# One position in GpSimd's order of the expert stage: the scatter of an expert stands behind a later gather

### Which function is being tuned?

```python
xe = jnp.zeros((E, C, H), x.dtype).at[flat_e, pos].set(x_rep, mode='drop')   # E = 64, C = 256, H = 512
gu = jnp.einsum('ech,ehf->ecf', xe, gate_up_proj)
g, u = jnp.split(gu, 2, axis=-1)
h = jax.nn.silu(g) * u
ye = jnp.einsum('eci,eih->ech', h, down_proj)                                # I = 192
...
y = jnp.sum(y_flat.reshape(-1, K, H) * topw.reshape(-1, K)[..., None], axis=1)
```

### What was edited?

In GpSimd's program the scatter of an expert runs five steps behind the gathers instead of four. After the scatter of expert j comes the gather of expert j+6 instead of j+5; the first scatter stands behind the gather of expert 5 instead of expert 4, and six scatters instead of five remain behind the last gather. No other engine's program, no buffer and no wait is changed.

```diff
-                pipeline(pool, [(0, gather), (4, scatter)], E, 6)
+                pipeline(pool, [(0, gather), (5, scatter)], E, 6)
```

### What did one profiled run look like?

One profiled execution on the slowest core, in us unless ns is written; L12 is line 12 of the kernel. 1 busy time (PEld: TensorE's weight loads), 2 busy tenths in 40 slices (PEclk: granted clock), 3 DMA queues, 4 the chain that ended last, 5 costly groups with the idle time before them and its releaser, 6 DMA issues. The chain is left out here.

```text
span 2764.0 us, 42240 instructions
## 1 busy us (share of the span) xinstructions
PE 2458.4 (89%) x16082; PEld 1264.2 (46%) x16082; DVE 1742.6 (63%) x2574; ACT 1190.4 (43%) x1549; POOL 1642.8 (59%) x711
## 2 busy tenths in 40 slices
PE   8899999999999999867699999999595788888888
PEld 3344444444444444335577777777352222222244
DVE  5767677766776777149555444444266877777457
ACT  1105555555555555624133333333221465556633
POOL 1006999988988989831256656565136376458633
PEclk9999999999999999989699999999797999999998
DMA  6523435343543343553399999999711000000032
GB/s 224 192 58 82 93 83 124 82 96 83 125 107 87 85 92 66 115 170 124 114 254 255 244 242 248 239 252 246 209 68 39 16 9 19 11 13 5 9 111 84
DMA packets 160680, 330.08 MB, mean 119 GB/s; under 512 B 19728, under 2 KB 72592, under 8 KB 151056
## 3 DMA queue, kind: packets, MB, share of 16 engines
q0 software_dynamic: 39696, 145.77, 24.7%
q1 hardware_dynamic: 120832, 182.17, 20.3%
HBM read 180.30 MB, written 79.17 MB: 94 GB/s over the span
## 5 line engine op out<-in xcount | busy, mean ns | idle before, releaser
L677 DVE TENSOR_REDUCE at_top<-at_pair 128x2 f32<-128x1024 f32 x512 | 622.4, 1221 | 270.4 <-PE at_pair L511 270.4
L369 POOL TENSOR_TENSOR at_acc<-at_acc,at_prob 128x2048 f32<-128x2048 f32 x155 | 721.1, 4652 | 101.7 <-DMA at_prob<-at_prob 78.5
L615 ACT ACTIVATE at_prob<-at_pair 128x1024 f32<-128x1024 f32 x512 | 523.2, 1026 | 490.6 <-PE at_pair L533 467.7
L533 PE MATMUL at_pair<-at_q,at_k 64*128 64x512 f32 x2048 | 416.2, 486 | 0.0
L1005 DVE TENSOR_REDUCE at_top<-at_pair 128x2 f32<-128x1024 f32 (+3 forms) x320 | 329.9, 1060 | 115.2 <-PE at_pair L895 58.8
L981 ACT ACTIVATE at_prob<-at_pair 128x1024 f32<-128x1024 f32 (+3 forms) x320 | 281.2, 896 | 216.5 <-PE at_pair L882 116.1
L511 PE MATMUL at_pair<-at_k,at_q 64*128 64x512 f32 x2048 | 342.7, 416 | 12.8 <-issue 8.4
L1539 PE MATMUL ex_ps_g<-ex_xeT,ex_gu 128*128 128x256 f32 x1536 | 346.3, 382 | 0.0
L1509 POOL DMA_INDIRECT mid_x2sum<-ex_y,ex_to x128 | 206.1, 1610 | 210.5 <-issue 158.2
L1539 PEld LDWEIGHTS ex_ps_g<-ex_xeT,ex_gu 128*128 128x128 f32 x1536 | 290.0, 192 | 37.7
L547 PE MATMUL at_ps_v<-at_prob,v 128*32 128x512 f32 x2048 | 274.1, 607 | 2.6 <-ACT at_both L621 2.6
(11 more groups left out here) (238 smaller groups left out, 3200.8 us busy)
## 6 DMA issues: line engine op xcount, KB each, us to landing
at_prob<-at_prob POOLq DMA_DIRECT2D x65, 1024.0 KB, 7.4
ex_gu<-in_gate_up SPq DMA_DIRECT2D x64, 768.0 KB, 6.1
mid_qk<-at_k SPq DMA_DIRECT2D x64, 256.0 KB
ex_dn<-in_down SPq DMA_DIRECT2D x64, 256.0 KB, 4.4
at_k<-mid_qk SPq DMA_DIRECT2D x8, 1024.0 KB, 8.4
at_q<-mid_qk SPq DMA_DIRECT2D x32, 256.0 KB, 6.5
at_q<-mid_qk SPq DMA_DIRECT2D x128, 64.0 KB, 5.6
mid_ctx<-at_ctx SPq DMA_DIRECT2D x32, 256.0 KB, 2.3
```

The costliest lines, as they stand in the source:

```text
L369: pool.tensor_tensor(acc[u % 2][:], acc[u % 2][:], prob[s % NP][:], ALU.add).then_inc(pool_done, 1)
L533: mm = pe.matmul(to[:, r, :], k[g % 2][p][at, kt * P:(kt + 1) * P], q[u % 3][p][o][at, :], start=False, stop=(o == 1))
L615: act.activation(prob[s % NP][:, 2 * p:2 * p + 2, :], bank("score", 2 * s + p)[:], ACT.Exp, scale=D ** -0.5).then_inc(exp_done, 1)
L677: dve.reduce_max(top[u % 2][:, 2 * p:2 * p + 2, j, part], bank("top", n)[:], AX).then_inc(top_done, 1)
```

### How long did it take before?

| | |
|---|---|
| median of 3 runs | 2770.02 us (2763.41 to 2770.52) |
| the profiled execution | 2765.82 us, its span 2764.0 us |
| TensorE busy over the span | 2458.4 us, 89% |
| GpSimd busy over the span | 1642.8 us, 59% |
| first to last start of an expert's scatter | 1378.0 to 1962.1 us |

### What happened to the run time?

Change in run time: +1.3%.

The changed kernel takes 2801.36 us (median of 4 runs, 2800.62 to 2807.45) against 2770.27 us before: ratio 1.0128, 95% interval 1.011 to 1.0146. It is slower by 31 us. The profiled executions took 2802.01 and 2765.82 us, with spans of 2800.2 and 2764.0 us.

The account below looks back on a forecast made before the run. The prediction took the DMA engines to bound the kernel where the change acts; 6 us saved against 5 us added came to nearly nothing, so it forecast 2769 us, between 2754 and 2783 us.

Parts of the forecast that it names:

- TensorE's wait for gathered rows goes: Expert stage: gathering one round ahead removes TensorE's 21.7 us wait in 24 places, but most becomes other waiting.
- The scatter's own chain paces the round: Expert stage, GpSimd: each scatter follows the landing of the scatter before; 63 rounds of 9.27 us each, not paced by TensorE.
- the 2.00 us that GpSimd stands idle before a scatter: GpSimd's 8.63 us round: 2.00 us idle before the second scatter, read as waiting for the scatter before to land.
- the DMA engines may go from 0.96 to 0.98 busy: Full rounds, about 500 us: a DMA share rising from 0.96 to 0.98 would save about 10 us, of which 6 counted.
- What the change adds stands at the start: First scatter waits for one more gather, needing expert 3 turned: at most one round, 9 us, put at about 5 us.
- The strongest way to the slower side: Scatter chain starts a full round later, keeps its pace, 9 us stay: 2779 us; slower by over 0.3% had chance 0.27.

### Why was the prediction wrong?

The main cause of the measured 31 us is where the gate and up loads leave in a round, the time from one expert's scatter to the next. Freed from waiting for gathered rows, TensorE runs ahead until ScalarE's result must wait for an earlier scatter to land, and in the long rounds that follow these 768 KB loads leave about 2.2 us after a scatter's start instead of 7.3 us, that is, behind the scatter instead of some 2 us ahead of the next. The DMA engines run dry as the scatter sets out (a share under 0.5 in 51 of the 400 microseconds from 1500 to 1900 us, against 8 before), and then scatter, gathers and weights come at once; the scatter's second half lands 7.21 us after its start instead of 6.29 us, and since each scatter waits for the one before, the round grows from 9.26 to 10.05 us. Both directions were shown: with the weight loads alone held back in the kernel before, so that the gate and up load leaves with the scatter, the time rose to a ratio of 1.0124, against 1.0128 for the change; and with the gate and up load alone held a little in the changed kernel, so that it leaves 4.4 us after the scatter, it fell to 0.9965 of the time before.

Point by point:

- *TensorE's wait for gathered rows goes.* Right: 21.7 us in 24 places before, none afterwards.
- *The scatter's own chain paces the round, not TensorE; the 2.00 us that GpSimd stands idle before a scatter are the wait for the scatter before to land.* Right, and the reason that the 21.7 us could not simply be won: that landing came at 1647.11 us, 1.14 us ahead of the scatter that it let go.
- *So the round stays as it is, since the order and the bytes of a round are the same, and the DMA engines may go from 0.96 to 0.98 busy, which saves 6 us.* This is the step that failed. The bytes were the same, but not when they were asked for: in the stretch from 1500 to 1900 us the engines fell from 0.95 to 0.88 busy, and the rounds cost 35.4 us more instead of 6 us less. The prediction took the time a scatter needs to land for a constant; it rose by 0.9 us with the weights' place beside it, and that is set by TensorE, an engine off the scatter's chain. Before 1500 us the gain that was forecast is there: behind a first round of 10.38 us come twelve of 8.93 us each, against 9.28 us for the same experts before. ScalarE waits for the landing nine times in these rounds already, and they are still short. Then come two long ones (9.71 and 11.09 us), for which no run shows the reason; behind them the gate and up load has slipped from 4 to 5 us after the scatter's start to 1 to 3 us, and the rounds stay long.
- *What the change adds stands at the start, about 5 us.* Near, and a little high: the first scatter starts 2.8 us later in its profile, 3.8 us counted from the first gather of the stage.
- *The strongest way to the slower side was a scatter chain that starts 9 us late and keeps its pace.* The side was right and the mechanism was not: the late start is the smaller part (2.8 of the 38.2 us at the last scatter), and the pace changed, from 9.24 us a round over the stage (the prediction's 9.27 us counts to the second half of the last scatter) to 9.80 us. The gate that ScalarE waits at, the landing of an earlier scatter, was in the program to be read; before the change the result came 2.1 us after that landing (1647.11 and 1649.19 us), while a result that waits for it comes 0.2 us after it, so the gate was some 1.9 us from binding, and the change lets TensorE run up to a whole round further ahead.

The Trainium skill, "DMA: Bandwidth & Descriptors", sections "Issuing engines are not separate DMA queues" and "Queues, rings and completion order", says that DMAs started by ScalarE, SyncE or GpSimd run on the same 16 DMA engines and that each engine takes turns between the queues that have work, a packet at a time. That fits a scatter which lands later beside a large load of another queue (7.21 us from its second half's start instead of 6.29 us); no run here shows the turns themselves.

What stays open: how the later landing divides between the microseconds in which the engines are dry and those in which everything comes at once; what first tips the round over about 1500 us, since the first two long rounds come before the load has slipped; the down loads' share (with both loads held in the changed kernel, only the down loads moved, to just ahead of the scatter, and it took 2833.74 us); and some 9 us by which the changed order, with four result buffers in either order (2769.82 against 2760.37 us), is still behind. Moving ScalarE's split of the down weights ahead of its result brought back two fifths of the loss (2789.02 us), so its program order is part of how TensorE is held, but not the cause.

### What carries over to other kernels?

When an engine is freed from one wait, look for the next gate in its way and for what it then triggers late: here a transfer of another queue, which belongs to no row of the change. Where DMA engines are 0.96 busy and a serial chain waits for a landing, count not only the bytes of a round but also when they are asked for (at equal bytes the rounds here ran from 9.00 to 10.55 us); read from the timeline how long before or after the chain's own transfer the others leave, and whether they are still under way when it starts. An added wait can be the cure: with TensorE held, before it turns an expert's rows, until the scatter four experts before is about to start, the ratio went from 1.0128 back to 0.9999, and with the gate and up load held to 0.9965.

### What did the runs show of the hardware that was not expected?

- The stage has two rhythms with the same program order on every engine but for one wait: 9.00 us a round with the gate and up load held until TensorE has come to the turn of the same expert's rows, 10.05 us without. The changed kernel itself begins at 8.93 us a round and moves into the slow rhythm within the run, and does not come back to stay.
- A semaphore raised by an instruction of its own behind an indirect DMA in GpSimd's program came before that DMA's row was over. The load that waited for such a raise left at 1646.90 us, where the row of the scatter ahead of the raise begins at 1646.89 us and lasts 1.63 us. In TensorE's program too: the load that waited for a raise behind the eight transposes of a turn left at 1654.69 us, and the transposes begin at 1656.56 us. In these runs such a raise marks a place in the program, not work done.
